# One table for sums and feed-forward pieces in an attention kernel on one core

**Profiler page.** How to read it: one execution, slowest core, us unless ns; L and a number is a source line. 1 busy time by engine, 2 the same in 40 slices (tenths; PEclk the granted TensorE clock), 3 DMA queues, 4 the chain that set the end, 5 groups by cost and what they waited for, 6 DMA issues and landing times.

```text
span 4929.5 us, 82343 instructions
## 1 busy us (share of the span) xinstructions
PE 4216.9 (86%) x34360; PEld 1402.6 (28%) x34360; DVE 3004.1 (61%) x5322; ACT 4008.6 (81%) x3287; POOL 213.5 (4%) x196
## 2 busy tenths in 40 slices
PE   7989888888888888888888888888888888888887
PEld 5642222222222222222222222222222222222223
DVE  6752266666665666666665666666566666656566
ACT  5679988888888888888888888888888888888883
POOL 2320000000000000000000000000000000000001
PEclk9999999999999999999999999999999999999998
DMA  4464443344334434433443344344334434433440
GB/s 116 137 131 70 72 78 61 56 78 78 60 57 78 73 55 66 78 61 57 77 78 56 61 78 66 58 71 78 57 60 78 67 62 67 78 61 57 77 77 22
DMA packets 257659, 350.50 MB, mean 71 GB/s; under 512 B 114192, under 2 KB 215440, under 8 KB 232336
## 3 DMA queue, kind: packets, MB, share of 16 engines
q1 hardware_dynamic: 257296, 345.35, 40.5%
HBM read 292.24 MB, written 52.95 MB: 70 GB/s over the span
## 4 chain that ended last, share of the span: by engine, by line
ACT 32%; PE 27%; DVE 21%; SPq 7%; issue 7%; DMA 4%; POOL 1%; DVEq 0%; POOLq 0%; ACTq 0%
ACT room L805 31%; PE ps L1420 8%; PE ps L1405 8%; PE ps L1458 5%; SPq L592 4%; DMA sm<-fused_t 4%; DVE r_hi L1037 3%; PE ps L1443 2%; SPq L616 2%; PE ps L1431 1%; DVE xT L1039 1%; DVE xnT L1039 1%; DVE q_t L1026 1%; DVE q_t L1027 1%; DVE q_xn L1023 1%
## 5 line engine op out<-in xcount | busy, mean ns | idle before, releaser
L805 ACT ACTIVATE room<-ps 128x1024 f32<-128x1024 f32 (+1 forms) x2816 | 3755.8, 1421 | 677.9 <-PE ps L1405 651.2
L1420 PE MATMUL ps<-room,vt 128*16 128x256 f32 (+1 forms) x18080 | 1695.8, 484 | 1.9 <-issue 1.9
L1405 PE MATMUL ps<-qs,room 64*128 64x512 f16 x8198 | 1418.2, 401 | 301.0 <-ACT room L805 279.2
L1405 PEld LDWEIGHTS ps<-qs,room 64*128 64x128 f16 x8198 | 298.7, 95 | 1777.4 <-ACT room L805 1242.9
L1037 DVE CAST r_hi<-room 128x2048 f16<-128x2048 f32 x420 | 514.3, 1225 | 372.4 <-ACT room L805 371.9
L1420 PEld LDWEIGHTS ps<-room,vt 128*16 128x16 f32 x18080 | 407.6, 97 | 762.7 <-issue 565.9
L1039 DVE TENSOR_TENSOR xnT<-room,r_hi 128x2048 f16<-128x2048 f32 x210 | 481.4, 2293 | 7.2
L1039 DVE TENSOR_TENSOR xT<-room,r_hi 128x2048 f16<-128x2048 f32 x210 | 481.4, 2293 | 7.2
L1458 PE MATMUL ps<-wguT,m_xqT 128*128 128x352 f32 x960 | 357.1, 495 | 126.2 <-DVE m_xqT L1081 126.2
L1068 DVE TENSOR_TENSOR m_x<-ps,m_x 128x256 f32<-128x256 f32 x60 | 25.5, 425 | 616.0 <-PE ps L1443 616.0
L1443 PE MATMUL ps<-wo,m_f 128*128 128x256 f32 x240 | 120.9, 657 | 226.8 <-POOL m_f L692 226.8
(11 more groups left out here) (187 smaller groups left out, 2766.1 us busy)
## 6 DMA issues: line engine op xcount, KB each, us to landing
room<-k_parts SPq DMA_DIRECT2D x520, 256.0 KB, 9.6
vt<-v_gated SPq DMA_DIRECT2D x65, 1024.0 KB, 18.0
qs<-q_parts SPq DMA_DIRECT2D x520, 32.0 KB, 10.4
gqb<-q_gates SPq DMA_DIRECT2D x256, 64.0 KB, 2.1
fused_t<-fs SPq DMA_DIRECT2D x512, 32.0 KB, 1.7
vht<-v_parts SPq DMA_DIRECT2D x65, 224.0 KB, 15.4
room<-in_L_attn_x_dram SPq DMA_DIRECT2D x16, 512.0 KB, 4.4
v_gated<-vz SPq DMA_DIRECT2D x64, 128.0 KB, 2.2
```

The source lines that it names most:

```text
L805: act.activation(res[:, c, o:o + m, :], ps[:, o:o + m, :], ACT.Sigmoid, scale=2 * SHARP / QK_UP ** 2, bias=-2 * SHARP * THRESH).then_inc(b ...
L1405: ins = pe.matmul(ps[:, BANK[n % 2] + i, :], ks[o:o + HROWS, par, h // 2, kt * P:(kt + 1) * P], qs[o:o + HROWS, par, h // 2, :], start=Tru ...
L1420: ins = pe.matmul(ps[32 * h:32 * h + w, SUM_BANK, cols], v, r, start=at == 0, stop=at == KT - 1, skip_group_check=True)
```

**Timings so far.**

- median of 3 runs: 4910.47 us (4898.54 to 4918.2)
- the profiled execution: 4931.23 us, of which the span of the trace is 4929.5 us
- busy in the span: PE 4216.9 us (86%), ACT 4008.6 us (81%), DVE 3004.1 us (61%), POOL 213.5 us (4%)
- granted TensorE clock: 0.944 of full speed on the mean

**Computes.**

```python
x_norm = _layernorm(x, gamma, beta)
q, k = l2_normalize(heads(x_norm @ w_q)), l2_normalize(heads(x_norm @ w_k))   # 16 heads of 16
v = heads(x @ w_v)
align = jnp.einsum('bhqd,bhkd->bhqk', q, k)
resonance = 0.5 + 0.5 * jnp.tanh((align - 0.27) * 15.0)
modulation = resonance * gate_q[..., :, None] * gate_k[..., None, :]
fused = jnp.einsum('bhqk,bhkd->bhqd', modulation, v)
x = _layernorm(x + (fused @ w_o + b_o))
h = silu(fp4_linear(x, w_gate)) * fp4_linear(x, w_up)      # 704 wide
out = _layernorm(x + fp4_linear(h, w_down))
```

**Change tried.** The tables are new: the order of the pieces is H, D, P, X, G, the converted positions are 3, 6, 15, 18, 21, 24 and 27, and the sums are spread around the pieces. On VectorE `add_h` and two conversions now stand ahead of `add_x`, both norms of a unit run through one chain of instructions (`norms`) ahead of `grid_x`, and `turn_x` follows `grid_x` directly. The piece P now waits for `add_h` (which frees C_BANK), X and D0 lose a wait. On SP, x and the fused rows of units with g > 0 are loaded ahead of the wait for the unit before; in units with g = 0 two of the four gate loads come ahead of the fused rows.

```diff
-CONV = (9, 12, 15, 18, 21, 24, 27)
+CONV = (3, 6, 15, 18, 21, 24, 27)
...
 SUMS = {
-    1: [(0, ALL)], 3: [(1, ALL), (2, RIGHT)], 4: [(2, LEFT), (3, ALL)], 7: [(4, ALL)],
...
+    1: [(0, ALL)], 3: [(1, ALL), (2, LEFT)], 7: [(2, RIGHT)], 8: [(3, PARTS)],
...
+    23: [(14, ALL), (15, PARTS), (16, LEFT)], 26: [(16, RIGHT), (17, ALL), (18, PARTS)], 28: [(19, ALL)], 30: [(20, ALL), (22, RIGHT)],
...
-CONVERT = {"grid_x": (9,), "add_h": (12,), "turn_x": (15,), "gate0": (18,), "gate1": (21,), "gate2": (24,), "gate3": (27,)}
+CONVERT = {"turn_h": (3,), "add_h": (6,), "turn_x": (15,), "gate0": (18,), "gate1": (21,), "gate2": (24,), "gate3": (27,)}
...
-BEGIN = {5: "P", 17: "X", 19: "G0", 25: "G1", 31: "G2", 34: "G3"}
-END = {0: "H0", 1: "H1", 8: "D0", 12: "D1"}
-GATE_ACT = {22: 0, 27: 1}
-EARLY = (0, 8, 12, 17, 31, 34)
+BEGIN = {9: "P", 17: "X", 21: "G0", 24: "G1", 29: "G2", 33: "G3"}
+END = {1: "H0", 2: "H1", 4: "D0", 6: "D1"}
+GATE_ACT = {23: 0, 28: 1}
+EARLY = (1, 2, 4, 9, 33)
...
+                def load_fused():
+                    sp.wait_ge(b_st, 32 * HG * HG * j)
                     sp.sem_inc(sp_pass, 1)
                     load_sums(m_f[:, :, :], j - 1, g, 0).then_inc(l_f, 16)
                     load_sums(m_f2, j - 1, g, 1).then_inc(l_f, 16)
+
+                first = isinstance(u, int) and u == 0
+                if begins(j, g) and g > 0:
+                    load_x()
+                    load_fused()
+                sp.wait_ge(b_ev, u + 1)
+                sp.sem_inc(sp_pass, 1)
+                if not first:
+                    store_sums(j if g else j - 1, (g - 1) % HG)
+                if begins(j, g) and g == 0:
+                    load_x()
+                    load_gates(range(2))
+                    load_fused()
+                    load_gates(range(2, HG))
+                else:
+                    load_gates(range(HG))
...
+            def norms(k, e):
+                rows = ([(0, m_x1[:, k % 2])] if k is not None else []) + ([(1, m_xo[:, e % 2])] if e is not None else [])
...
+                for i, a in rows:
+                    d = mark(dve.bn_stats(m_lst[:, i, :], a))
+                need(d)
...
+                v, y, ha, t = (m_ln[:, i, c0:c1] for i in range(4))
+                after(dve.tensor_scalar(v, m_lmv[:, c0:c1, 1], LN_EPS, None, ALU.add))
                 rsqrt(y, v, ha, t)
...
-                    normed = norm_x1(b, g % 2)
-                    convert_after(u, "norm_x1")
-                    grid_x(b, g % 2, normed)
-                    convert_after(u, "grid_x")
                 if ends(j, g):
                     add_h(e, e % 2)
                 if begins(j, g):
                     convert_after(u, "add_h")
-                if ends(j, g):
-                    norm_out(e, e % 2)
-                if begins(j, g):
-                    convert_after(u, "norm_out")
+                    add_x(b, g % 2)
+                    convert_after(u, "add_x")
+                    normed = norms(b, e if ends(j, g) else None)
+                    convert_after(u, "norms")
+                    grid_x(b, g % 2, normed)
+                    convert_after(u, "grid_x")
                     turn_x(b)
...
                     pe.wait_ge(l_fa, k + 1)
-                    wait(pe, l_hT, 2 * k)
+                    wait(pe, l_fin, k)
...
                     pe.wait_ge(l_xq, k + 1)
-                    wait(pe, l_fin, k)
...
-                        pe.wait_ge(l_r, k + 1 if isinstance(k, int) and k == NT - NTAIL - 1 else k + 2)
```

More of the change, by code:

```diff
@@ L608, in unit, with load_gates, load_x @@
                 b, i = j // QB, j % QB
[L610 to L618, removed]
-                if begins(j, g):
-                    k = u - HG
-                    wait(sp, l_r, k)
+                def load_gates(heads):
+                    for h in heads:
+                        sp.dma_start(gqb[32 * h:32 * h + 32, :],
+                                     gqd[b, g * HG + h:g * HG + h + 1, bass.ds(i * BLK, BLK)]
+                                     .to_broadcast([32, BLK])).then_inc(b_gq, 16)
+                def load_x():
+                    wait(sp, l_r, u - HG)
                     sp.sem_inc(sp_pass, 1)
-                    sp.dma_start(m_x[:, :], x_tile[k]).then_inc(l_x, 16)
-                    sp.wait_ge(b_st, 32 * HG * u)
+                    sp.dma_start(m_x[:, :], x_tile[u - HG]).then_inc(l_x, 16)
+                def load_fused():
+                    sp.wait_ge(b_st, 32 * HG * HG * j)
                     sp.sem_inc(sp_pass, 1)
@@ L1002, in keep_last @@
                     ins.then_inc(a_lastev, 1)
-            def normalize(dst, src):
-                after(dve.bn_stats(m_lst[:, :], src))
-                dve.sem_inc(dve_pass, 1)
-                after(dve.bn_aggr(m_lmv[:, :], m_lst[:, :]))
-                v, y, ha, t = (m_ln[:, i:i + 1] for i in range(4))
-                after(dve.tensor_scalar(v, m_lmv[:, 1:2], LN_EPS, None, ALU.add))
-                rsqrt(y, v, ha, t)
-                return dve.tensor_scalar(dst, src, m_lmv[:, 0:1], y, ALU.subtract, ALU.mult)
+            def norms(k, e):
+                rows = ([(0, m_x1[:, k % 2])] if k is not None else []) + ([(1, m_xo[:, e % 2])] if e is not None else [])
+                if k is not None:
+                    dve.wait_ge(l_r, k + 1)
+                if e is not None:
+                    dve.wait_ge(l_fin, e + 1)
+                for i, a in rows:
+                    d = mark(dve.bn_stats(m_lst[:, i, :], a))
+                need(d)
+                dve.sem_inc(dve_pass, 1)
+                for i, a in rows:
+                    d = mark(dve.bn_aggr(m_lmv[:, i, :], m_lst[:, i, :]))
+                need(d)
+                c0, c1 = rows[0][0], rows[-1][0] + 1
+                v, y, ha, t = (m_ln[:, i, c0:c1] for i in range(4))
+                after(dve.tensor_scalar(v, m_lmv[:, c0:c1, 1], LN_EPS, None, ALU.add))
+                rsqrt(y, v, ha, t)
+                for i, a in rows:
+                    ins = dve.tensor_scalar(a, a, m_lmv[:, i, 0:1], m_ln[:, 1, i:i + 1], ALU.subtract, ALU.mult)
+                    if i == 0:
+                        normed = mark(ins)
+                    else:
+                        ins.then_inc(l_out, 1)
+                return normed if k is not None else None
             def to_grid(dst, src, w, scales, xn, e, t):
@@ L1068, in add_x @@
                 dve.tensor_tensor(m_x1[:, par], ps[:, C_BANK, 0:D], m_x[:, :], ALU.add).then_inc(l_r, 1)
-            def norm_x1(k, par):
-                dve.wait_ge(l_r, k + 1)
-                return chain.mark(normalize(m_x1[:, par], m_x1[:, par]))
             def grid_x(k, par, normed):
```

25 lines of the change are left out of this document (9 added, 16 removed).

**Effect.** Faster: a run takes 13.9% less time than it did.

The changed kernel takes 4227.24 us (median of 4 runs, 4222.38 to 4233.16) against 4914.34 us for the kernel before: a ratio of 0.8605, 95% interval 0.8578 to 0.8632. The prediction was 4205 us, 22 us too low and well inside its range. The profiled execution took 4233.16 us for a span of 4231.4 us, at a mean granted clock of 0.991 instead of 0.944.

What follows compares the result with a forecast made beforehand. ScalarE was taken as the bound: 57.50 + 2 x 0.46 + 1.32 = 59.7 us a unit. 553.6 + 60 x 59.7 + 89.0 = 4224.6, then + 1.7 - 20.8 = 4205 us; range 4128 to 4361 us.

Steps and rivals of the forecast that it cites:

- the two holes: ScalarE's idle gaps of 4.80 us (P waits for GpSimd's fused rows) and 3.98 us (G0 waits for `m_xqT`), both to go.
- The low clock goes with the pauses: On TensorE, the 1.2 GHz stretches were to vanish with its waits, leaving the forecast sum as it stood.
- The rival of 4307 us: One 3.3 us low-clock stretch stays in each unit on TensorE, costing 1.65 us: 61.4 us a unit; chance 0.20.
- The floor of 57.50 us by unit 1: Unit 1, without feed-forward pieces, kept ScalarE busy 57.50 of 57.50 us; taken as the minimum for a unit.
- the occupancy of ScalarE: Alternative floor from ScalarE's busy time in units 4 to 63: 59.4 us, giving 60.7 us a unit and 4265 us.
- the new table costs about 1.3 us a unit: Overfull slot pairs on TensorE: excess 0.57, 0.11 and together 0.64 us, added as 1.32 us a unit.
- a pair of slots has 1.85 us of room: On TensorE, 2.71 us per slot pair less scores of 0.54 and 0.32 leaves 1.85 us for sums and pieces.
- 2 x 0.46: Two small sigmoids a unit on ScalarE, 0.46 us each, added to the floor of 57.50 us.
- the spare is over 2.5 us: For g = 0, P comes four slots later, 5.4 us, against its old wait of 2.93 us on TensorE.
- the spare of 1.0 us: VectorE's chain to X ends 12.1 us after group 8; TensorE reaches X at 13.1 us.
- no doubling: VectorE's small joint-norm steps, 128 x 2 instead of 128 x 1, were taken as no slower; doubling would add about 3 us.
- 20.8 above the median: The earlier profiled execution lay 20.8 us above the median of its runs; this was subtracted from the forecast time.

Runs made afterwards that it cites:

- run 1: The kernel before with only SP's loads of x and the fused rows moved up, old tables and VectorE order kept: 4644.97 us, 0.9417.
- run 2: The kernel before with only `turn_x` and the conversion behind it put ahead of the norm of the output rows: 4781.18 us, 0.9693.
- run 3: The kernel before with both the moved-up loads and `turn_x` ahead of the output norm, old tables kept: 4491.30 us, 0.9105.
- run 6: The changed kernel with the next unit's loads issued one per ScalarE group from the fourth on, value load cut in two: 4189.37 us, 0.849.
- run 7: The changed kernel with four half sums moved out of the fullest slots of the table: 4267.37 us, 0.8648.
- run 8: The changed kernel with four half sums moved and the next unit's loads spread over ScalarE's groups: 4213.37 us, 0.8538.
- run 10: The changed kernel, loads still in bursts, but key, query and value loads cut to one partition per tile from the third unit on: 4189.64 us, 0.8489.
- run 11: The changed kernel with spread loads, but SP's order of stores, gates, x and fused rows taken back to the old one: 4222.29 us, 0.8546.
- run 5: The changed kernel measured again unaltered, as comparison for the runs beside it: 4226.31 us, 0.8562.

**Why the prediction came out as it did.**

- **What bounds the kernel, and the two holes: right.** Both waits are gone, and runs 1 and 2 take them away one by one.
- **The low clock goes with the pauses: right.** Runs 1 to 3 show the mean clock rising with each wait removed (0.944 before, 0.950, 0.975 and 0.982 in runs 2, 1 and 3), and in units 4 to 63 of the changed kernel the clock falls five times, each time behind a pause of 1.9 to 2.1 us (in run 6, with no such pause there, never). The rival of 4307 us falls. The Trainium skill's rule on such loops, weighed there (TensorE: Matmul & The Clock Gate, section HAM oscillation), agrees with this.
- **The floor of 57.50 us by unit 1: right, against the occupancy of ScalarE.** An undisturbed unit lasts 59.05 us with two small sigmoids and the table's losses in it, less than the 59.4 that the busy time of before gave for the sigmoids alone. By that floor (Perfetto Trace Analysis in the Trainium skill, section Identifying the Most-Contended Engine) it would have been 4265 us.
- **The step "the new table costs about 1.3 us a unit" was mis-sized.** It measured 0.71, and most of it elsewhere. The rule behind it, that a pair of slots has 1.85 us of room, is refuted by runs 7 and 8. The sum also left out a pair: by the same prices (42,43) hold 0.97 + 1.46 us, as much as (20,21), and with it the rule would have given 1.9 us.
- **The step "2 x 0.46" for the small sigmoids** measured 0.84 in sum.
- **A term was missing:** the disturbed units, 0.69 us a unit. The prediction took TensorE's work as steady once no wait of the profile was left. Runs 6 and 10 show that the loads' traffic disturbs it.
- **P: "the spare is over 2.5 us" was wrong, though the changed kernel shows no wait.** That sum stood for g = 0 and rested on the slots alone. In the 15 units with g = 0 of the changed kernel the addition ends 2.2 us ahead of P in eight, 1.0 to 1.7 in five, and right ahead of it in two. Run 11, with all units loaded the late way, has a spare of 0.9 to 1.8 us in 24 units and none in the others: in the unit shown P comes 4.6 us later rather than 5.4, and the chain to it grew by 4.1 us. The contention with the conversion, the longer gate loads and the later landing were not in the working.
- **X: the spare of 1.0 us** measured 1.7, because the chain lasts 11.6 us instead of 12.1 and X comes 0.2 us later. The choice of "no doubling" for the 128 x 2 steps was right: 0.16 us each, as 128 x 1.
- **The rest of the sum.** The part ahead of the units was 5.1 us longer in the profiled execution, by no part of the change: over all runs it is 553.5 to 558.8 us, with either table. And "20.8 above the median" was carried over from the profiled run of before; the new one lies 5.9 us above its median. The miss of 22 us is, within rounding, 5.1 + 60 x 0.04 - 0.8 + 14.9: mostly this last step, and hardly the units.
- **The share of each edit.** The prediction gave each hole to its own edit. In the old table that is so (441 us for both); in the new one the table alone closes them but for some 20 us. The prediction had no step for what the edits are worth on top of each other.

**What to carry to other kernels.**

When one stream fills a unit, ask for each helper chain how late it may come, and test it with the table that it will run under: the same edit was worth 287 us in one table and some 30 in another. Spread background loads over the whole unit once the waits are gone, since a burst that cost nothing beside an idle engine costs 37 us beside a full one (runs 5 and 6). And a sum that is met says little on its terms: check each against its own row.

**What the hardware showed unexpectedly.**

- TensorE pauses with no wait in the profile while the kernel's own loads hold the DMA engines at about 0.9: 25 pauses and 27.1 us in the changed kernel, against 2.3 us with the loads spread and 2.4 with their bytes cut. All 25 stand at one place in a count of 256 TensorE instructions and end 1.3 to 2.0 us behind a packet of the instruction queue. The 60 units lose 60 x 0.69 = 41 us by them, more than the pauses themselves; behind five of those in the units the clock fell.
- GpSimd's addition of 128 x 256 took 0.72 us alone and up to 2.86 us beside VectorE's conversion (run 11). In 34 of 34 such cases it ended 0.58 or 0.59 us behind the cast or subtraction during which it had started.
